# A first pass that leads by 28 steps in place of 44, with two steps in every turn

## What was changed

The leading loop has 28 steps in place of 44 (`HALF_A` is 16, `A_STEPS` is 32). Every turn takes two steps until the 512 steps are used up. The second half of the first unit's maxima is now finished in the main part, so its split moves from VectorE to GpSimd, and its load, with the load of the first-pass inputs of pair 1, moves to the first pair's queue work.

```diff
         def a_steps(n):
             def upto(m):
-                return min(ALL_A, START_A + 2 * m - m // GROUPS)
+                return min(ALL_A, START_A + 2 * m)
             return range(upto(n), upto(n + 1))
...
-            load_m(0, 0, 1)
             sp.wait_ge(k_stored[0], 32 * HG)
             sp.wait_ge(q_stored[0][1], 64)
-            load_a(1, 0)
             for c in range(STORED_FIRST, NC):
...
                     load_sums(i - 1)
+                if is_first(i):
+                    load_m(0, 0, 1)
+                    load_a(1, 0)
                 load_m(i, 1, 0)
...
+            split_max(pool, nc.gpsimd, 1)
             for p in range(PAIRS):
                 split_max(pool, nc.gpsimd, 4 * p + 2)
...
-START_A = A_STEPS + 12
+START_A = HALF_A + 12
```

## The computation

```python
xn = _layernorm(x, axis=-1)
# attention of layer 0
q = (xn @ Wq.T + bq) * HEAD_DIM ** (-0.5)
k = xn @ Wk.T
v = xn @ Wv.T + bv
q = q.reshape(bsz, tgt_len, NUM_HEADS, HEAD_DIM)
scores = jnp.einsum('bthd,bsd->bhts', q, k)
probs = jax.nn.softmax(scores, axis=-1)
ctx = jnp.einsum('bhts,bsd->bthd', probs, v)
# x = x + ctx @ Wo.T + bo + h @ Wd.T, with h = silu(xn @ Wg.T) * (xn @ Wu.T);
# layer 1: layernorm, a linear attention with running sums, and the same kind of FFN
```

## The kernel as it stood

| | before |
|---|---|
| median of 3 runs | 859.55 us |
| the profiled execution, its own time | 858.23 us |
| its span in the profile | 856.3 us |
| TensorE / VectorE / ScalarE busy | 95% / 88% / 81% of the span |
| first matmul of the leading loop | 53.73 us |
| first score matmul of the main part (line 1323) | 126.23 us |
| last maximum of the first pass ends (line 979) | 686.8 us |
| maxima, line 979: 512 | 587.2 us busy on VectorE |

### Profiler output for the unedited kernel

One profiled execution on the slowest core, in us unless ns is written; L12 is line 12 of the kernel. 1 busy time (PEld: TensorE's weight loads), 2 busy tenths in 40 slices (PEclk: granted clock), 3 DMA queues, 4 the chain that ended last, 5 costly groups with the idle time before them and its releaser, 6 DMA issues.

```text
span 856.3 us, 17842 instructions
## 1 busy us (share of the span) xinstructions
PE 811.2 (95%) x7076; PEld 278.9 (33%) x7076; DVE 751.6 (88%) x905; ACT 690.5 (81%) x1266; POOL 185.1 (22%) x196
## 2 busy tenths in 40 slices
PE   8969999999999999999999999999999999699997
PEld 5523442222222222222222222222222223255656
DVE  7938889999999999999999999999999923978986
ACT  4724449999999999999999999999999998465572
POOL 3514661000010010001001000100100011557675
PEclk9979999999999999999999999999999999889999
DMA  5164220222131231313124031321402011201001
GB/s 139 51 137 101 59 59 16 56 41 50 32 83 25 51 94 22 70 47 66 36 42 97 14 74 47 66 55 22 97 14 51 29 51 39 64 1 49 13 26 38
DMA packets 38012, 45.43 MB, mean 53 GB/s; under 512 B 14564, under 2 KB 27108, under 8 KB 36392
## 3 DMA queue, kind: packets, MB, share of 16 engines
q1 hardware_dynamic: 37064, 42.51, 21.3%
q10 hardware_dynamic: 864, 1.77, 0.7%
HBM read 26.15 MB, written 13.63 MB: 46 GB/s over the span
## 4 chain that ended last, share of the span: by engine, by line
PE 66%; DVE 22%; SPq 4%; ACT 3%; issue 2%; DMA 2%; POOL 1%; DVEq 0%; ACTq 0%; POOLq 0%
PE ps L1337 28%; PE ps L1323 25%; DVE negmax L979 12%; PE ps L1167 5%; PE ps L1300 3%; PE ps L1179 2%; SPq L404 1%; ACT probs L847 1%; PE ps L1427 1%; DVE probs L925 1%; ACT qa L814 1%; DVE arena L1076 1%; DMA q_far<-arena 1%; DVE tmp L894 1%; DVE arena L1095 1%
## 5 line engine op out<-in xcount | busy, mean ns | idle before, releaser
L979 DVE TENSOR_REDUCE negmax<-ps 128x1 f32<-128x1024 f32 x512 | 587.2, 1214 | 44.2 <-PE ps L1300 44.1
L847 ACT ACTIVATE probs<-ps 128x512 f32<-128x512 f32 x1024 | 549.5, 595 | 32.8 <-PE ps L1323 10.4
L1337 PE MATMUL ps<-probs,v_st 128*32 128x256 f32 x4096 | 327.0, 391 | 10.5 <-ACT probs L847 10.4
L1323 PE MATMUL ps<-qb,kb 50*128 50x512 bf16 x1024 | 310.8, 381 | 0.2
L1300 PE MATMUL ps<-ka,qa 48*128 48x512 bf16 x980 | 300.5, 382 | 6.7 <-DMA ka<-k_far 5.0
L1337 PEld LDWEIGHTS ps<-probs,v_st 128*32 128x32 f32 x4096 | 80.7, 108 | 225.4 <-ACT probs L847 215.1
L1323 PEld LDWEIGHTS ps<-qb,kb 50*128 50x128 bf16 x1024 | 63.3, 93 | 212.3 <-ACT probs L847 194.0
L342 POOL CAST nm_parts<-nm_turned 128x32 bf16<-128x32 f32 x30 | 6.9, 229 | 480.6 <-DVE nm_turned L988 480.6
L1167 PE MATMUL ps<-xnT,wT 128*128 128x512 f32 x192 | 98.0, 637 | 13.1 <-ACT arena L737 12.6
L633 POOL TENSOR_TENSOR arena<-arena 128x512 f32<-128x512 f32 x48 | 62.8, 1317 | 55.8 <-ACT arena L739 55.7
L1300 PEld LDWEIGHTS ps<-ka,qa 48*128 48x128 bf16 x980 | 57.7, 93 | 35.1 <-issue 17.1
(11 more groups left out here) (111 smaller groups left out, 459.3 us busy)
## 6 DMA issues: line engine op xcount, KB each, us to landing
qa<-q_near SPq DMA_DIRECT2D x16, 256.0 KB, 4.1
qb<-q_near SPq DMA_DIRECT2D x16, 256.0 KB, 4.3
v_st<-arena SPq DMA_DIRECT2D x16, 256.0 KB, 3.9
qb<-nm_parts SPq DMA_DIRECT2D x256, 1.0 KB, 1.7
c_scr<-ctx_raw SPq DMA_DIRECT2D x16, 256.0 KB, 2.0
xres<-_attn_hidden_states_dram SPq DMA_DIRECT2D x8, 256.0 KB, 7.0
q_near<-arena SPq DMA_DIRECT2D x32, 64.0 KB
q_far<-arena SPq DMA_DIRECT2D x32, 64.0 KB
```

The source lines that it names most:

```text
L847: nc.scalar.activation(probs[:, g % 2, k, :], ps[:, b_bank(g, k), :], ACT.Exp).then_inc(exp_done, 1)
L979: nc.vector.tensor_reduce(negmax[:, par, h // (HPG // 2), h % (HPG // 2), tt:tt + 1], ps[:, slot:slot + 2, :], AX.XY, ALU.max, negate=True ...
L1323: nc.tensor.matmul(ps[:, b_bank(g, k), :], kb[rows, par, kt * P:(kt + 1) * P], qb[rows, par, 4 * slot + k, :], start=True, stop=True).then ...
L1337: last = nc.tensor.matmul(ps[32 * q:32 * q + 32, 7, cols], v_st[:, par, kt, slot, :], probs[:, g % 2, q, cols], start=(u_g == 0 and half = ...
```

## Expected

The prediction took TensorE to bound the leading loop and VectorE to be tightest in the main part, with maxima every 1.13 us. Savings of 4 us and 0.5 us gave 855 us, between 849 and 861 us.

## Timing with the edit

New time over old: 1.0047, so close to no change.

The changed kernel takes 863.99 us (median of 6 runs, 862.8 to 864.33), the kernel before beside it 859.88 us (6 runs). The ratio is 1.0047, with a 95% interval of 1.0032 to 1.0062: slower by about half a per cent.

A forecast was written before the change was run, and what follows sets the result against it.

The forecast's parts named there:

- The leading loop ends about 4 us earlier: Leading loop, bound by TensorE: taking out 16 steps should end it about 4 us earlier.
- The sum: Leading loop: 16 steps of 0.32 us are 5.1 us; 2.8 us behind the 84 us wait, plus a 0.94 us stall.
- one known wait on a query store at 84 us: Leading loop: matmuls wait 1.66 us for ScalarE, itself waiting for a query store; time saved ahead of it lengthens the wait.
- The main part gains about 0.5 us, between 6 less and 4 more: Main part, over 15 units with one added maximum each: 6 us less to 4 us more, likeliest about 0.5 us less.
- The mechanism: Main part, unit boundary: the 32nd maximum fills VectorE's first idle gap (0.68 us); the second (0.57 us) should shrink.
- The way to a slower kernel: Main part, lead of six turns: loads of maxima 1 us late in each of 14 half units, ending near 868 us.

## Afterwards

### Why the prediction was wrong

The main cause: the leading loop spreads its 55 other pieces evenly over its steps, so with 28 steps the maximum behind which the first half unit's maxima are sent on (the 17th step's) ends at 98.4 us in place of 83.6 us. The load of those maxima stands in the one DMA queue ahead of the stores of query chunk 4, and ScalarE needs those stores done before it may write to their buffer again. The queue issued nothing for 14 us, ScalarE then waited 8.52 us for such a store, TensorE 6.70 us for ScalarE, and the main part began 4.9 us later. With that load moved behind the stores of chunks 4 and 5, the changed kernel took 853.2 us, 0.61% less than the kernel before, and the main part began at 122.05 us in place of 131.09 us; the same move in the kernel before changed nothing (859.07 us); and the kernel before, all 44 steps kept, with its first maxima made as late took 865.28 us.

- **The leading loop ends about 4 us earlier.** This is the step that failed: it ended 4.9 us later. The sum counted what 16 steps cost TensorE, allowed for one known wait on a query store at 84 us, and took it that the rest of the queue would run as before. But the step that completes half a unit releases an entry of that queue, and that step had moved; the wait that this made, 6.70 us on TensorE, was no term of the sum. Once the block was gone the loop ended 4.2 us earlier than in the kernel before. That is the forecast size, but in part by luck: the sum took 0.32 us for a step, while one step fewer between two pieces saved 0.50 us; and it left out the clock, which cost that kernel about 1.3 us behind 84 us (twelve matmuls in 2.93 us in place of 1.60 us).
- **The main part gains about 0.5 us, between 6 less and 4 more.** The mechanism was right: VectorE's idle time fell from 1.25 us a unit (0.68 and 0.57 us; in every second unit 0.92 and 0.57 us) to 0.29 or 0.45 us and took up the added maximum. The stretch from the first turn to the last context copy grew by 1.1 us, inside the range and on its other side, since a unit became 0.06 us longer (37.06 us in place of 37.01 us). Two steps in every turn with the old lead of 44 took 858.64 us, no change clear of the noise.
- **The way to a slower kernel: a load of maxima about 1 us late in each of 14 half units.** It named the right kind of load and the wrong place. The waits of the main part name no DMA ahead of a matmul or an exponential. The load that did the damage was the very first, and it hurt by what stood behind it in the queue, not by landing late itself.

### What to carry to other kernels

When a loop carries two kinds of work spread evenly, taking iterations out moves every milestone in it: ask of each one that other engines wait for at what time, not at what iteration, it is reached. In a queue that works in program order, a transfer that waits holds all that stands behind it, so put a load that waits for fresh results behind the stores whose data are ready and whose buffers are wanted back. A step that was added to the tightest engine can be nearly free where that engine starves at a regular place (here 0.06 us for a maximum of 1.13 us), and the idle time in front of its rows tells how much room there is.

### What the runs showed of the hardware

The wait of TensorE for ScalarE in the leading loop cost more than its 6.70 us, because TensorE came back at a lower clock. Windows of the kernel after (stretch, its length, busy time and count of each engine, granted TensorE clock as a share of full speed, DMA share, GB/s), and then of the changed kernel with the load of the first maxima moved behind the stores of query chunks 4 and 5:

```profile
core 0: us, PE busy (x) PEld busy (x) DVE busy (x) ACT busy (x) POOL busy (x), PEclk, DMA share, GB/s
...
84.00:98.00 14.00, 14.00 (x58) 7.62 (x58) 6.95 (x6) 6.80 (x13) 9.94 (x9) 0.88 0.08 24
...
113.00:120.00 7.00, 6.93 (x25) 4.33 (x26) 2.09 (x2) 2.20 (x5) 5.95 (x5) 0.55 0.19 56
120.00:126.00 6.00, 6.00 (x23) 2.49 (x22) 3.23 (x4) 3.47 (x6) 1.35 (x2) 1.00 0.27 80
```

```profile
84.00:98.00 14.00, 13.54 (x51) 7.15 (x52) 6.20 (x6) 7.05 (x13) 9.19 (x8) 0.88 0.23 67
...
113.00:120.00 7.00, 7.00 (x29) 3.09 (x27) 3.96 (x4) 4.68 (x8) 4.40 (x4) 1.00 0.23 67
```

After the long wait the granted clock was 0.55 from 113 to 120 us, for the most part the lower of its two levels (1.2 GHz of 2.4), while the engine counts as busy; then it was 1.00 again. Twelve small matmuls took 2.93 us there (115.62 us) and 1.60 us at full clock (127.70 us in the same trace). From the product that ended the wait to the first turn the kernel after needed 131.09 - 113.07 = 18.0 us; with the load moved, the same product is the second of the two pieces that start at 106.00 us, so it starts at about 107.0 us, and it is 15.0 us from there to the first turn. So the clock cost some 3 us on top of the wait. The Trainium skill, "TensorE: Matmul & The Clock Gate", Part 1, says that the array's clock has these two levels and that activity releases the higher one; the traces agree, with 0.55 after the wait and 1.00 in the stretch behind it.

The clock can be lower behind a short wait too. At 84 us both loops stop for nearly the same time, 1.66 us before and 1.67 us after. In the kernel before the clock stayed at 1.00; in the kernel after the mean from 84 to 98 us was 0.88, and its twelve matmuls at 85.09 us took 2.91 us. It fell as well in the kernel with the load moved (0.88, 2.93 us at 85.85), there behind a wait of 1.79 us. What tells the two cases apart was not tried; from 66 to 84 us, the wait included, TensorE had been busy for 15.98 us before and for 14.44 us after.
